# Sharing a gate-and-up product, folding a half block of down, and reordering the gate seam and both ends of a two-MLP kernel

### What does this kernel compute?

```python
def attn(x, w_gate, w_up, w_down):
    s = silu(einsum('bsh,ih->bsi', x, w_gate))
    k = int(0.5 * I)
    _, idx = top_k(-abs(s), k)               # the k smallest of each row ...
    s = set_to_zero(s, idx)                  # ... are set to 0
    s = s * einsum('bsh,ih->bsi', x, w_up)
    return einsum('bsi,hi->bsh', s, w_down)

def ffn(x, ...):                              # weights: int4, groups of 64, (q - zero) * scale
    h = silu(einsum('bsh,ih->bsi', x, Wg)) * einsum('bsh,ih->bsi', x, Wu)
    return einsum('bsi,hi->bsh', h, Wd)

x = x + layernorm(attn(layernorm(x), ...))
x = x + layernorm(ffn(layernorm(x), ...))
```

### What does the change do?

I is cut into 21 full blocks and one of 64 rows (`LAST`).

- Gate and up of the second MLP: the 64 remaining rows of gate and the 64 of up share one product of 128 rows (`MIXED`, number 42), so 43 products per block replace 44. Silu reads its partitions 64 to 127 and writes 0 to 63.
- Both downs: the last contraction block holds the 64 rows twice on the left side (high halves on partitions 0 to 63, low halves on 64 to 127), against the high half of the weights twice, and a second matmul takes the high halves by the weights' low halves (zero on 64 to 127). So that block takes two matmuls where others take three. All matmuls use 128 partitions. To set this up there are small copies and memsets on VectorE.
- The seam of the gate product: the transposes of the fourth x1 tile go inside the fourth product, and the first product of the second half takes all matmuls that need high halves first, those with x1's low half last.
- The start: VectorE alone scales the first tile, and the second tile's transposes go inside the first product. The end: the last tile's statistics are begun early, and its rows are normalised and stored in two halves.

```diff
-            def products(bank, lhs, rhs, blocks, at, width, rows_last=P, before=None):
-                n = 0
-                for kb in range(blocks):
+            def products(bank, lhs, rhs, blocks, at, width, before=None, low_last=None):
+                high, low = ((0, 0), (0, 1)), ((1, 0),)
+                terms = [(kb, high if low_last or kb == IB - 1 else high + low) for kb in range(blocks)]
+                terms += [(kb, low) for kb in range(blocks if low_last else 0)]
+                for i, (kb, parts) in enumerate(terms):
                     if before:
                         before(kb)
-                    m = rows_last if kb >= blocks - 2 else P
-                    for hx, hw in ((0, 0), (0, 1), (1, 0)):
-                        last = nc.tensor.matmul(PS[:, 4 + bank, at:at + width], lhs(hx, hw, kb, m), rhs(hx, hw, kb, m),
-                                                start=n == 0, stop=n == 3 * blocks - 1)
-                        n += 1
+                    if i == blocks:
+                        low_last()
+                    for n, (hx, hw) in enumerate(parts):
+                        last = nc.tensor.matmul(PS[:, 4 + bank, at:at + width], lhs(hx, hw, kb), rhs(hx, hw, kb),
+                                                start=i + n == 0, stop=i == len(terms) - 1 and n == len(parts) - 1)
                 return last
...
                 def first_split(kb):
+                    if kb == 4:
+                        x_transposed(1)
                     if kb % 4 == 0:
                         pe.wait_ge(split_lo, 1 + kb // 4)
...
-                for first in range(2):
-                    for t in (2 * first, 2 * first + 1):
-                        n = tp_x(b, t)
-                        pe.wait_ge(lo_done[n % 2], n // 2 + 1)
-                    for n in range(4):
-                        bank, g = gu_group(b, n)
-                        pe.wait_ge(bank_free[bank], g)
-                        last = gate_up(n, first * 2 * P, 2 * P)
-                        if first:
-                            last.then_inc(mm_done[bank], 1)
-                        if first == 0 and n % 2:
-                            x1_transposed(2 + n // 2)
-                for n in range(4, 2 * IB):
+                for t in range(2):
+                    n = tp_x(b, t)
+                    pe.wait_ge(lo_done[n % 2], n // 2 + 1)
+                for n in range(4):
+                    def fourth_rows(kb):
+                        if kb == 3:
+                            x1_transposed(3)
+
+                    bank, g = gu_group(b, n)
+                    pe.wait_ge(bank_free[bank], g)
+                    gate_up(n, 0, 2 * P, fourth_rows if n == 3 else None)
+                    if n == 1:
+                        x1_transposed(2)
+                for n in range(4):
+                    def low_rows():
+                        for t in (2, 3):
+                            place = tp_x(b, t)
+                            pe.wait_ge(lo_done[place % 2], place // 2 + 1)
+
+                    if n == 0:
+                        for t in (2, 3):
+                            place = tp_x(b, t)
+                            pe.wait_ge(hi_done[place % 2], place // 2 + 1)
+                    bank, _ = gu_group(b, n)
+                    gate_up(n, 2 * P, 2 * P, None, low_rows if n == 0 else None).then_inc(mm_done[bank], 1)
+                for n in range(4, MIXED + 1):
...
                 def silu(kb):
...
+                    if 2 * kb == MIXED:
+                        nc.scalar.activation(ring_s[kb % 4][0:LAST], PS[LAST:P, 4 + bank, :], ACT.Silu,
+                                             scale=un[LAST:P, S_G:S_G + 1]).then_inc(mixed_ready, 1)
...
                 def hb_low(kb):
...
+                    dst = hT[:, 1, kb, :] if m == P else hT[LAST:P, 0, kb, :]
+                    nc.vector.tensor_tensor(dst, ring_h[kb % 4][0:m], hT[0:m, 0, kb, :], ALU.subtract)\
...
             def h_low(b, t, part):
...
+                    nc.vector.tensor_copy(hT[LAST:P, 0, IB - 1, at[1]], hT[LAST:P, 1, IB - 1, at[1]])\
+                        .then_inc(lo_done[place % 2], 1)
...
+                def last_rows():
+                    t, y, h = BT - 1, Y[:, BT - 1, :], D // 2
+                    dve.wait_ge(bank_free[t], group(b, 18, t) + 1)
+                    nc.vector.bn_stats(st[:, t, 6:12], y[:, h:D]).then_inc(last_stats, 1)
...
+                    for cols in (slice(0, h), slice(h, D)):
+                        then(nc.vector.tensor_scalar(y[:, cols], y[:, cols], mv[:, t, 0:1], rs[:, t:t + 1],
+                                                     ALU.subtract, ALU.mult))
+                        nc.vector.tensor_tensor(y[:, cols], y[:, cols], x1_row[:, cols], ALU.add).then_inc(out_ready, 1)
```

More of the change, by code:

```diff
@@ L23 @@
 IB = 2 * JB
-PL = I // 2 - (JB - 1) * P
+LAST = I - (IB - 1) * P
+HIGH_ROWS = I // 2 - (JB - 1) * P
 NU, UW = 8, D // 8
@@ L28 @@
 BU_HALFS = 2 * KB * BW
+LAST_HALFS = 2 * KB * (P + LAST)
 BT = 4
@@ L280, in build @@
         hb_hi, hb_lo = sem("hb_hi"), sem("hb_lo")
+        mixed_ready = sem("mixed_ready")
+        last_stats = sem("last_stats")
         out_ready, out_stored = sem("out_ready"), sems("out_stored", BT)
@@ L284, in build, with rows_of, group @@
         block = ctx.enter_context(nc.Block())
+        def rows_of(kb):
+            return P if kb < IB - 1 else LAST
         def halved(j):
             return 2 * j + 2 if j < 2 else j + 3
-        def group(b, g):
-            return 8 * NCH + b * 19 + g
+        def group(b, g, bank):
+            return 8 * NCH + b * 19 + g - (b + (g > 14) if bank == BT - 1 else 0)
         def gu_group(b, n):
-            return n % BT, group(b, 4 + n // BT)
+            return n % BT, group(b, 4 + n // BT, n % BT)
         def tp_h(b, t, part):
@@ L341, in unit_out @@
                 sp.wait_ge(u_lo, n + 1)
-                if kind < 2:
-                    dst, width = wgu_dram[c][:, kind * BU_HALFS:(kind + 1) * BU_HALFS], KB * BW
-                else:
-                    dst, width = wdb_dram[c], IB * UW
-                sp.dma_start(dst, halves(n % 2, width)).then_inc(u_stored[n % 2], 16)
+                src = halves(n % 2, IB * UW if kind == 2 else KB * BW)
+                if kind == 2:
+                    dst = wdb_dram[c]
+                elif c < JB - 1:
+                    dst = wgu_dram[c][:, kind * BU_HALFS:(kind + 1) * BU_HALFS]
+                else:
+                    at = (P + LAST) * (1 - kind)
+                    dst = wgu_dram[c][:, 0:2 * LAST_HALFS].rearrange("p (x n) -> p x n", x=2 * KB)[:, :, at:at + P + LAST]
+                    src = src.rearrange("p (x n) -> p x n", x=2 * KB)[:, :, 0:P + LAST]
+                sp.dma_start(dst, src).then_inc(u_stored[n % 2], 16)
             chunk_in(0)
@@ L552, in _ @@
                     rstd(norm(b, 2 * BT + t), t)
-                    pool.wait_ge(out_ready, b * BT + t + 1)
-                    pool.dma_start(out[b * BT + t], Y[:, t, :]).then_inc(out_stored[t], 16)
+                    if b * BT + t < NT - 1:
+                        pool.wait_ge(out_ready, b * BT + t + 1)
+                        pool.dma_start(out[b * BT + t], Y[:, t, :]).then_inc(out_stored[t], 16)
+            for n, cols in enumerate((slice(0, D // 2), slice(D // 2, D))):
+                pool.wait_ge(out_ready, NT + n)
+                pool.dma_start(out[NT - 1][:, cols], Y[:, BT - 1, cols]).then_inc(out_stored[BT - 1], 16)
             for t in range(BT):
-                pool.wait_ge(out_stored[t], 16 * NB)
+                pool.wait_ge(out_stored[t], 16 * (NB + (t == BT - 1)))
         @block.scalar
@@ L640, in _ @@
             chunk_magnitude(0)
-            x_norm(0)
             chunk_high(0, first_half)
@@ L896, in dequantise @@
                 then(nc.vector.tensor_tensor(w4, wi, z, ALU.subtract))
-                nc.vector.tensor_tensor(w4, w4, s, ALU.mult).then_inc(w_ready, 1)
+                scaled = nc.vector.tensor_tensor(w4, w4, s, ALU.mult)
+                if kind == 2:
+                    then(scaled)
+                    scaled = nc.vector.tensor_copy(w4[LAST:P, JB - 1, 1, :], w4[0:LAST, JB - 1, 1, :])
+                scaled.then_inc(w_ready, 1)
             def unit_low(n):
@@ L903, in unit_low @@
                 dve.wait_ge(u_hi, n + 1)
-                nc.vector.scalar_tensor_tensor(out=hl[:, width:2 * width], in0=raw(1 + n % 2, width),
-                                               scalar=mul[:, m:m + 1], in1=hl[:, 0:width], op0=ALU.mult,
-                                               op1=ALU.subtract).then_inc(u_lo, 1)
+                last = nc.vector.scalar_tensor_tensor(out=hl[:, width:2 * width], in0=raw(1 + n % 2, width),
+                                                      scalar=mul[:, m:m + 1], in1=hl[:, 0:width], op0=ALU.mult,
+                                                      op1=ALU.subtract)
+                if kind == 2:
+                    then(last)
```

(135 more changed lines are left out.)

48 lines of the change are left out of this document (31 added, 17 removed).

### Where does the old version spend its time?

How to read it: one execution, slowest core, us unless ns; L and a number is a source line. 1 busy time by engine, 2 the same in 40 slices (tenths; PEclk the granted TensorE clock), 3 DMA queues, 4 the chain that set the end, 5 groups by cost and what they waited for, 6 DMA issues and landing times.

```text
span 2878.8 us, 45463 instructions
## 1 busy us (share of the span) xinstructions
PE 2817.4 (98%) x19848; PEld 1957.6 (68%) x19848; DVE 2017.9 (70%) x2767; ACT 1282.3 (45%) x1306; POOL 277.1 (10%) x297
## 2 busy tenths in 40 slices
PE   7999999999989999999999999999999999999998
PEld 5666666666656886447998444898744689854477
DVE  7578687888989586987886797988689793221102
ACT  6333334884884453366353535635345542011100
POOL 1000000325336100000000000000000000000000
PEclk9999999999999999999999999999999999999999
DMA  5677766656636424333344332352433234232222
GB/s 197 185 258 254 246 238 239 218 190 235 221 119 236 185 89 182 125 119 121 142 171 164 114 151 101 119 201 96 189 129 116 110 129 162 96 111 98 101 109 99
DMA packets 83111, 458.05 MB, mean 159 GB/s; under 512 B 6880, under 2 KB 29664, under 8 KB 57056
## 3 DMA queue, kind: packets, MB, share of 16 engines
q1 hardware_dynamic: 66016, 393.27, 37.5%
q0 software_dynamic: 16896, 61.87, 5.6%
HBM read 347.11 MB, written 108.00 MB: 158 GB/s over the span
## 4 chain that ended last, share of the span: by engine, by line
PE 80%; DVE 7%; DMA 6%; ACT 4%; issue 2%; POOL 1%; SPq 0%; ACTq 0%; POOLq 0%; DVEq 0%
PE psum L1203 77%; DMA wgu_dram<-weights 3%; DVE search_rows L966 3%; PE psum L1193 3%; ACT y_rows L624 2%; DMA search_rows<-in_sd 1%; DMA rows<-in_wg_a 1%; POOL y_rows L537 1%; DVE candidates L976 1%; DMA su_dram<-y_rows 1%; DMA weights<-s_dram 1%; ACT y_rows L582 1%; DVE rows L912 1%; DVE weights L843 1%; DVE weights L904 0%
## 5 line engine op out<-in xcount | busy, mean ns | idle before, releaser
L1203 PE MATMUL psum<-weights,transposed 128*128 128x256 f16 (+2 forms) x14592 | 1834.0, 288 | 13.5 <-ACT y_rows L618 13.5
L1203 PEld LDWEIGHTS psum<-weights,transposed 128*128 128x128 f16 (+1 forms) x14592 | 1428.3, 98 | 406.3 <-ACT y_rows L618 14.1
L1203 PE MATMUL psum<-transposed,weights 128*128 128x512 f16 (+1 forms) x4608 | 919.6, 363 | 9.7 <-issue 9.7
L1203 PEld LDWEIGHTS psum<-transposed,weights 128*128 128x128 f16 x4608 | 453.2, 98 | 473.5 <-issue 10.3
L624 ACT ACTIVATE junk<-search_rows,candidates 128x2752 uint8<-128x2752 f32 x192 | 496.0, 2583 | 226.8 <-DVE candidates L976 189.4
L966 DVE TENSOR_SCALAR_CACHE_REDUCE junk<-search_rows,candidates 128x2752 uint8<-128x2752 f32 x186 | 572.3, 3077 | 4.3
L1117 DVE SCALAR_TENSOR_TENSOR y_rows<-psum,hb_scales,y_rows 128x512 f32<-128x512 f32 x88 | 66.1, 751 | 312.0 <-PE psum L1203 311.9
L618 ACT ACTIVATE y_rows<-psum,unscales 128x344 f32<-128x344 f32 x256 | 135.3, 540 | 300.0 <-PE psum L1203 282.3
L512 POOL TENSOR_TENSOR rstd<-mean_var,minus_half 128x1 f32<-128x1 f32 x64 | 35.3, 552 | 1840.7 <-DVE mean_var L815 1840.7
L729 ACT ACTIVATE y_rows<-psum,unscales 128x512 f32<-128x512 f32 x88 | 59.5, 676 | 302.5 <-PE psum L1203 302.5
L537 POOL TENSOR_TENSOR y_rows<-y_rows,weights 128x344 f32<-128x344 f32 x128 | 168.9, 1330 | 263.5 <-ACT y_rows L618 228.6
(11 more groups left out here) (116 smaller groups left out, 1419.6 us busy)
## 6 DMA issues: line engine op xcount, KB each, us to landing
weights<-wgu_dram SPq DMA_DIRECT2D x44, 2048.0 KB, 7.9
weights<-wda_dram SPq DMA_DIRECT2D x16, 2816.0 KB, 10.6
weights<-wdb_dram SPq DMA_DIRECT2D x16, 2816.0 KB, 9.5
s_dram<-y_rows POOLq DMA_DIRECT2D x32, 688.0 KB, 8.8
search_rows<-s_dram SPq DMA_DIRECT2D x16, 1376.0 KB, 8.2
weights<-s_dram SPq DMA_DIRECT2D x32, 688.0 KB, 4.7
su_dram<-y_rows POOLq DMA_DIRECT2D x32, 688.0 KB, 6.4
rows<-su_dram SPq DMA_DIRECT2D x16, 1376.0 KB, 12.0
```

The source lines that it names most:

```text
L1203: last = nc.tensor.matmul(PS[:, 4 + bank, at:at + width], lhs(hx, hw, kb, m), rhs(hx, hw, kb, m), start=n == 0, stop=n == 3 * blocks - 1)
```

### What were the times without the change?

| what | value |
|---|---|
| time, median of 3 runs | 2882.82 us (2878.2 to 2882.89) |
| profiled execution: time / span | 2880.55 us / 2878.8 us |
| mean granted TensorE clock (share of full speed) | 0.995 |
| PE busy (matmul) | 2817.4 us, 98% |
| DVE busy | 2017.9 us, 70% |
| ACT busy | 1282.3 us, 45% |
| POOL busy | 277.1 us, 10% |

### What happened to the run time?

The kernel now needs 1.7% less time.

| | before | after |
|---|---|---|
| time, median (lowest to highest) | 2880.51 us (2877.73 to 2882.89) | 2830.86 us (2826.77 to 2834.75) |
| runs | 4 | 4 |
| ratio, 95% interval | 1 | 0.9831 [0.982, 0.9843] |
| profiled execution: time / span | 2880.55 / 2878.8 us | 2830.32 / 2828.5 us |
| mean granted TensorE clock | 0.995 | 0.995 |

Between the two profiles the span shrank by 50.3 us.

The account below looks back on a forecast made before the run. The prediction took the columns TensorE streams as the bound. Gate-and-up 20.9, downs 14.0, seam 9.7 and both ends 3 sum to 47.6 us saved, so about 2835 us, range 2828 to 2846 us.

Parts of the forecast that it names:

- the shared gate-and-up product: Four token blocks: dropping one product of 24 matmuls in each, 96 in all at 0.218 us, saves 20.9 us.
- the downs: Down products: one matmul fewer in each of 128, at 0.109 us, saves 14.0 us.
- the forecast's 218: Forecast pace in ns of a 512-column matmul, from a 320.38 us stretch with 960 of them and 1020 of 256 columns.
- its 9.7 us of waiting: Gate product's seam: earlier transposes and later low-half matmuls cover PE's 2.4 us wait in each of four blocks.
- the start and the end together: Both kernel ends: transposes leave the first product's way, statistics and part of the last store go; 3 us, an estimate.
- The strongest way to the other side: Shorter blocks: TensorE waits some 13 us or more in each, ending near 2890 us; chance of slower 0.03.

### Why was the prediction right, and where its sum was off?

The main cause of the gain is columns that TensorE no longer streams. The forecast said that TensorE is the only bound in the four token blocks, so that a matmul removed comes off the end in full, and gave 20.9 us for the shared gate-and-up product and 14.0 us for the downs. Both hold, though a matmul of 512 columns is 216 ns rather than the forecast's 218, which was read from a stretch of 320.38 us with slow matmuls in it (the same stretch without them took 318.71 us). With the shared product computed twice the time rose from 2830.86 to 2852.08 us, and by 5.19 us in each block of the trace (20.8 us in all). With one more matmul in each of the 128 down products it rose to 2846.16 us, and by 3.51 us in each block (14.0 us). So 34.8 of the 50.3 us between the two profiles are columns, and in the blocks no new wait took their place.

The forecast gave the seam of the gate product (between the two halves of the first four gate and up products of a block) its 9.7 us of waiting. The wait was covered as forecast, but that term was too small. With the old seam alone put back the kernel took 2849.2 us, 18.3 us more, and the trace shows 4.16 us in each block: 2.42 us of wait, and about 1.7 us in which TensorE ran at half clock behind it. The same 1942 matmuls took 313.56 us behind a wait of 2.42 us and 312.00 us behind one of 0.8 us, with the clock at full speed. In the kernel before, the clock fell in three of four blocks, so the seam was worth about 9.7 + 3 x 1.6 = 14.5 us there. The step that failed was to read the wait's price from the list of waits alone. The Trainium skill, "TensorE: Matmul & The Clock Gate" (section "HAM oscillation — how this bites in real kernels"), counts half of a throttled stretch as lost. The trace agrees: by this count the 6 us at a mean granted clock of 0.73 behind the first wait lose 6 x 0.27 = 1.6 us, and the 1942 matmuls behind it took 1.6 us longer.

The forecast took 3 us for the start and the end together. The end gave 0.8 us: from the last matmul to the end of the span it was 2878.8 - 2867.05 = 11.75 us and is 2828.5 - 2817.52 = 10.98 us. The start gave nothing: with the old start put back the time is 2830.59 us. The new order starts the first product 2.1 us earlier (17.74 us instead of 19.83), but the second tile's product starts at 25.73 us instead of 24.97 us. The trace shows two things that give the gain back; no run parts them. The first 12 matmuls of the first product took 3.60 us, 300 ns each, where the same matmuls take 146 ns a few microseconds later, and the second tile's transposes stand behind them; the granted clock of these windows reads 1.00, so the trace does not show why they are slow. And VectorE's split of the weights now runs beside GpSimd's rstd of the second tile, which then takes 1.88 us instead of 0.55, and VectorE's own later work waits for it. The Trainium skill, "SBUF — State Buffer" (section "SBUF: two separate sides"), says that VectorE, with two inputs in SBUF, and GpSimd, reading SBUF, share a port pair that one of them holds for a whole instruction. The trace agrees: rstd starts at 14.18 us, inside the 1.64 us split that started at 14.02 us, and ends at 16.06 us, 0.4 us after the split; beside a VectorE subtraction with one input in PSUM (from 23.43 to 24.65 us) the rstd at 23.59 us took 0.55 us.

Two things the forecast did not have. The transposes of the masked rows got faster, because the rows are now read in order instead of every second element: 109 ns instead of 119 ns each, 352 of them, about 3.5 us; with the rows read in pairs again the kernel took 2833.95 us, 3.1 us more by the medians. Against it, the first stage got longer. It ended at 953.65 us in the one profile of the kernel before and between 957.15 and 960.87 us in all seven profiles of kernels with the change in it. The changed kernel's windows show one place of it, with a granted clock of 0.88:

```profile
236.00:250.00 14.00, 8.84 (x60) 0.88 0.52 169
```

where the kernel before had 1.00:

```profile
236.00:250.00 14.00, 11.20 (x77) 1.00 0.55 193
```

There ScalarE sits behind a store of split weights (idle for 13.07 us instead of 11.02) and evicts late. PE waits 5.16 us instead of 2.80, and the clock falls to half within the wait. The chain shows what follows, first after, then before:

```profile
249.37 33.71 PE psum L1294 x216
```

```profile
248.39 31.67 PE psum L1203 x216
```

TensorE goes on 0.98 us later and its next 216 matmuls take 2.04 us longer, so 3.0 of the 4.1 us arise here. All seven profiles with the change in it have a wait of 4.1 to 5.4 us at this place, and in all of them the clock falls within it. Undoing the start moved the end of the stage by 0.6 us only. Which other part of the change makes this wait longer was not tried and stays open; by its total the profile before was no outlier (2880.55 us against a median of 2880.51).

The sum by traces is 20.8 (gate and up) + 14.0 (downs) + 14.5 (seam) + 3.5 (transposes) + 0.8 (end) - 4.1 (first stage, the start in it) = 49.5 us of the 50.3. The two large terms were right by their mechanism. That the total of 47.6 us came within 2 us is partly luck: what the forecast had left out in the seam and the transposes (4.8 + 3.5 us) happened to offset the ends and the first stage (2.2 + 4.1 us), which it had wrong the other way.

The strongest way to the other side was that the threshold search, the chain that makes the second MLP's input (x1) or the weight loads would fall behind TensorE and make it wait in each block. None did: in the blocks PE's waits list nothing after the change.

### What carries over to other kernels?

Where TensorE is the only bound over a long stretch, count streamed columns: rows of padding that two products can share, or that can hold the low halves of another term, come off the end at the full pace of a matmul. A wait of TensorE can cost more than its length, so look at the granted clock in the window behind it; here moving the transposes fifteen matmuls earlier cut the wait from 2.42 us to 0.8 us and took away the fall of the clock too, and that was some three quarters of what the seam is worth (16.6 - 3.9 = 12.7 of 16.6 us). Reordering a start-up chain needs a look at which engines will then run side by side, not only at which instruction leaves the chain.

### What did the runs show of the hardware that was not expected?

TensorE's granted clock fell from full to half at a wait of 2.42 us (eight transposes ahead of it), in the wait's last 0.2 us or up to 1.4 us behind it, in seven of the eight such seams profiled (three of four before the change, four of four with the old seam put back), and behind none of four waits of 0.8 us. At one place of the first stage it fell within a wait of 4.1 to 5.4 us in all seven profiles with the change, and neither within nor behind the 2.80 us of the kernel before. So, since one wait of 2.42 us in eight brought no fall either, the length of the wait alone does not decide it. A transpose's weight load of 128 x 128 fp32 took 209 ns when the rows were read at every second element and 140 ns in order, and 16 transposes took 1.92 us instead of 1.75 us.
